# Second expert's weight split spread over four steps of the attention chain, in a fused token/attention/FFN kernel

## The chip, the cores and the metric

One NeuronCore of a Trainium2 chip runs the whole program. The metric is the device time of one execution in microseconds (us). Engines are named as in the profile: PE is TensorE (PEld its weight loads), DVE is VectorE, ACT is ScalarE, POOL is GpSimd, SP is SyncE, which here only issues DMAs.

## The reference

The input is 64 clips of 125 frames of 256 values. Three layers follow:

```
h = LN(tanh(pairs(x) @ Wd.T + bd) @ Wp.T + bp) * gamma + beta    # 62 tokens a clip
a = LN(h); q = a Wq; lat = (a Wk + a Wv) Wdown
h = h + softmax(clip(clip(q (lat Wupk)^T / 16) * decay)) (lat Wupv) Wo    # 16 heads of 16
z = LN(h); u = sigmoid(z Wu + bu); k = clip(ceil(4 u), 1, 4)
h = h + sum over i = 1..4 of [k >= i] (u / i) y[e = (s + i - 1) mod 4]
      with y[e] = relu(z W1[e] + b1[e]) W2[e] + b2[e]    # 4 experts, 256 -> 1024 -> 256
```

All four experts are computed for every token, and each token's gate weighs them (the weight may be 0).

## The kernel before

**Tiles and steps.** Two clips make a tile of 124 rows: 32 tiles, 16 pairs. A hand-written software pipeline runs steps s = 0 to 39 (LAST_STEP, L38). In step s the tile s-4 is at its scores and softmax, tile s-5 at its output projection and layer norm, tile s-6 at the transposes that make x2, the input of the experts. Every engine has a function `step(s)` that issues its instructions in a fixed order, and each engine runs its own list in order; semaphores join them.

**Products.** Each matrix operand is split into a high part (fp32r, made by ScalarE) and a low part (the rest, made by VectorE or GpSimd), and `split_product` (L991) makes three matmuls of them (L992 to L994). So expert weights need such a split too: ScalarE copies one of 8 parts (128x512) of `we_raw` to `we_hi` (`split_we`, L624, L626), GpSimd subtracts and writes `we_lo` (L492, L494).

**The attention chain of a step.** TensorE: scores (L1101), transposes of xn2 (L1111). VectorE: clip (L883). GpSimd: decay (L516). VectorE: `row_max` (L910), shift by it (L916), both from and to SBUF. ScalarE: exp (L681). Beside these, ScalarE copies pT (L664), inv_T (L668) and in odd steps q_sb (L672); VectorE scales the heads of tile s-5 (L865), ScalarE makes oT_hi (L685), GpSimd oT_lo (L525), and TensorE does the output projection with it (at_sum, L1202). Then VectorE adds it to the residual and takes statistics, GpSimd the reciprocal root (L537, L539), VectorE makes xn2 (L966). In odd steps GpSimd also computes the pair's root (L529, L531) and VectorE xn (L939), and ScalarE makes k_exp (L712), which the next step's scores read.

**Expert units.** The work of the experts is a list of units (`UNITS`, L49). A unit of a pair is 12 first-layer matmuls (two blocks of 128 hidden columns), a relu and high copy on ScalarE (L612, L618), a low part on VectorE (`ffn_lo`, L795) and 12 second-layer matmuls. Four such units finish one entry n of `SEQ`, a pair of one expert. Steps before DENSE = 29 hold two units (ua, ud), steps from DENSE on four (ua to ud); what is left runs in a linear loop after step 39. `SEQ` (L42 to L48) takes `_ahead` = 11 pairs of expert 0 first, then pairs of expert 1 and 0 in turn, then whole chunks of four tiles for the rest. All pair entries share one PSUM bank for their output, so the second layer of the next entry waits for `y_added`, which `add_output(n)` (L798, L806) signals when VectorE has added entry n to the residual. In dense steps it stands in the middle of VectorE's step (L941, L942), behind row_inv and xn, for the entry that ua finishes.

**Expert 1's weights.** `we_raw`, `we_hi1` and `we_lo1` lie over the front end's buffers, so SP issues their load in step Y_END = 26, once y_sum has reached 32 (L412 to L414). ScalarE and GpSimd split four parts at the very end of step 27 and four at the end of step 28 (L734 to L738, L548 to L550), and the first unit of expert 1 is ub of step 29. SP loads expert 2's weights at step 29 when all eight parts are split (L419 to L421) and reads pairs of x2 back for expert 1 (`load_pair`, L391).

Of the kernel before, what the change touches and what calls it, by code (L numbers as in the profile page):

```python
# [30 lines left out]
PARTS = 8  # L31
# [5 lines left out]
DENSE = Y_END + 3  # L37
# [4 lines left out]
_ahead = (DENSE - 7) // 2  # L42
# [77 lines left out]
def build(nc, xT, wdT, bdT, wpT, bp, gamma, beta, wq_in, wkT, wvT, wo_in, wdown_in, wupk_in, wupv_in,  # L120
          w12, b1T_in, b2, wu, bu, c_ident, c_decay, c_headmask, c_gate, out):
    ctx = ExitStack()
    with ctx:
# [190 lines left out]

        def turn_pair(s):
            return (s - 2) // 2 if s % 2 == 0 and 0 <= (s - 2) // 2 < PAIRS else None
# [36 lines left out]
        def _(sp):  # L353
# [45 lines left out]
            def step(s):  # L399
                for p in range(3, PAIRS):  # L400
                    if x_pair(s + 1) == p:
                        load_x(p)
                if s == 5:
                    sp.wait_ge(we0_lo_ok, PARTS // 2)
                    sp.dma_start(we_raw0, w12[0, :, WCOLS:]).then_inc(ld_we0, 16)
                p = (s - 7) // 2
                if s % 2 and 0 <= p < PAIRS:
                    sp.wait_ge(x2_lo_ok, 2 * (p + 1))
                    cols = slice(PC * (p % 2), PC * (p % 2 + 1))
                    for i, t in enumerate((x2_hi[0], x2_lo[0])):  # L410
                        sp.dma_start(x2_dram[p // 2, i, :, :, cols], t[:, :, cols].bitcast(F32)).then_inc(x2_stored[p % 2], 16)
                if s == Y_END:  # L412
                    sp.wait_ge(y_sum, TILES)
                    load_second(1)  # L414
                    sp.dma_start(b2_b[:, :, :].rearrange("p e d -> p (e d)"), b2.partition_broadcast(P)).then_inc(ld_b2, 16)
                for q in range(EARLY):
                    if s == (DENSE - 2 if q < 2 else DENSE - 3 + 2 * q):
                        load_pair(q)
                if s == DENSE:  # L419
                    sp.wait_ge(we_lo_ok, PARTS)  # L420
                    load_second(2)  # L421
# [37 lines left out]
        def _(pool):  # L459
# [32 lines left out]
            def split_we(e, i):  # L492
                pool.wait_ge(we_hi_ok, PARTS * (e - 1) + i + 1)
# [3 lines left out]
            def step(s):  # L497
# [16 lines left out]
                if tile_in(n4):  # L514
                    pool.wait_ge(clip_ok, n4 + 1)
                    nc.gpsimd.tensor_tensor(probs[:, n4 % 2, :, 0:S], probs[:, n4 % 2, :, 0:S],  # L516
                                            decay[:, :].unsqueeze(1).broadcast_to([P, HEADS, S]), ALU.mult).then_inc(decay_ok, 1)
                for t in y_tiles(s)[:2]:
# [4 lines left out]
                if tile_in(n5):  # L523
                    pool.wait_ge(oT_hi_ok, n5 + 1)
                    nc.gpsimd.tensor_tensor(oT_lo[:, :, :], oT[:, :, :], oT_hi[:, :, :].bitcast(F32), ALU.subtract).then_inc(oT_lo_ok, 1)  # L525
                p = norm_pair(s)
# [21 lines left out]
                if s in (DENSE - 2, DENSE - 1):  # L548
                    for i in range(4 * (s - DENSE + 2), 4 * (s - DENSE + 2) + 4):
                        split_we(1, i)  # L550
# [8 lines left out]
        def _(act):  # L559
# [64 lines left out]
            def split_we(e, i):  # L624
                act.wait_ge(ld_we[2 * i // PARTS], 16 * e)
                nc.scalar.activation(we_hi[e % 2][:, part(i)], we_raw[:, part(i)], ACT.Copy).then_inc(we_hi_ok, 1)  # L626

            def step(s):
# [28 lines left out]
                if tile_in(n5):  # L657
# [10 lines left out]
                    nc.scalar.activation(inv_T[:, :, :], ps_inv, ACT.Copy).then_inc(inv_T_ok, 1)  # L668
                if lat_pair(s) is not None:
# [12 lines left out]
                if tile_in(n5):  # L682
                    act.wait_ge(oT_ok, n5 + 1)
                    after(act, at_sum, n5)
                    nc.scalar.activation(oT_hi[:, :, :], oT[:, :, :], ACT.Copy).then_inc(oT_hi_ok, 1)  # L685
                hidden(turned[1])
# [47 lines left out]
                if s in (DENSE - 2, DENSE - 1):  # L734
                    if s == DENSE - 2:
                        act.wait_ge(y_sum, TILES)
                    for i in range(4 * (s - DENSE + 2), 4 * (s - DENSE + 2) + 4):
                        split_we(1, i)  # L738
# [20 lines left out]
        def _(dve):  # L759
# [107 lines left out]
            def step(s):  # L867
# [34 lines left out]
                if s < DENSE and s % 2 == 0 and s >= 10:  # L902
                    add_output((s - 10) // 2)
                y_center(y0)
# [36 lines left out]
                if s >= DENSE:  # L941
                    add_output(unit(ua)[0])  # L942
# [34 lines left out]

            for i in range(LINEAR + 1, len(UNITS)):
# [296 lines left out]
```

## Time and profile before

| | |
|---|---|
| runs | 1132.72, 1132.96, 1134.41 us; median 1132.96 |
| profiled execution, own time | 1135.17 us |
| profiled execution, span | 1133.0 us, 22258 instructions |
| TensorE clock granted, mean | 0.979 of 2.4 GHz |
| busy: PE, DVE, ACT, POOL | 94%, 56%, 55%, 26% of the span |

The profile shows one execution by the chip's profiler; times run from the start of its span. Busy PE is modelled from pipelined matmuls. A row of the timeline gives start, duration, engine, line, operation, operands and, in brackets, the idle time of the engine before it with what ended it. A row of busy time by stretch gives start:end, length, then busy time (and number of instructions) of PE, PEld, DVE, ACT and POOL, the granted TensorE clock, the DMA share and GB/s; a clock of 1.00 is 2.4 GHz and 0.50 is 1.2 GHz.

### The profile page before, as it was taken

To read this page: it belongs to the slowest core of one execution; us is meant where nothing else is said; L and a number is where in the kernel's file an instruction comes from. 1 tells how busy PE (TensorE), PEld (TensorE's weight loads), DVE (VectorE), ACT (ScalarE), POOL (GpSimd) and SP (SyncE) were. 2 spreads that over 40 slices of the span, in tenths; PEclk is the share of its full clock that TensorE was granted. 3 is DMA by queue.
4 is the path that set the end of the run, shared out by engine and by line. 5 is a ranking of instruction groups with operands and counts; after the bars stand their busy time and mean duration, and the time that the engine had idled before them with its cause. 6 is when DMAs were issued, how large, how long until landed. Compare 5 with 4: busy or idle time off the path is not lost.

```text
span 1133.0 us, 22258 instructions
## 1 busy us (share of the span) xinstructions
PE 1065.4 (94%) x8920; PEld 989.9 (87%) x8920; DVE 630.5 (56%) x1311; ACT 626.5 (55%) x1303; POOL 299.1 (26%) x353
## 2 busy tenths in 40 slices
PE   4978689999999999789999999999999999999997
PEld 4867689999999998689989999999999999999997
DVE  2545558777777778667665323324555465334333
ACT  3454567777767666666665554444444444444443
POOL 3565544555555543442221000100000000000000
PEclk9998889999999999899999999999999999999999
DMA  5202100111111002121101111122111211113211
GB/s 174 77 19 74 37 13 26 37 38 38 37 38 37 19 20 97 52 100 31 37 21 36 55 44 65 37 111 72 37 36 37 73 36 37 55 55 86 78 55 36
DMA packets 29370, 58.50 MB, mean 52 GB/s; under 512 B 3410, under 2 KB 19540, under 8 KB 28244
## 3 DMA queue, kind: packets, MB, share of 16 engines
q1 hardware_dynamic: 29268, 57.09, 15.6%
q8 instruction: 71, 1.16, 0.4%
q14 instruction: 31, 0.25, 0.1%
HBM read 44.89 MB, written 12.19 MB: 50 GB/s over the span
## 4 chain that ended last, share of the span: by engine, by line
PE 78%; DVE 8%; POOL 6%; ACT 4%; issue 3%; DMA 0%; SPq 0%; ACTq 0%; DVEq 0%; POOLq 0%
PE psum L992 24%; PE psum L993 23%; PE psum L994 23%; PE psum L1101 2%; DVE probs L916 2%; DVE row_max L910 1%; PE psum L1138 1%; POOL probs L516 1%; DVE fh_lo L795 1%; POOL oT_lo L525 1%; POOL we_lo L494 1%; PE psum L1111 1%; PE psum L1169 1%; POOL x_lo L470 1%; POOL we_lo L489 1%
## 5 line engine op out<-in xcount | busy, mean ns | idle before, releaser
L795 DVE TENSOR_TENSOR fh_lo<-psum,fh_hi 128x496 fp32r<-128x496 f32 x256 | 172.4, 674 | 337.0 <-ACT fh_hi L618 337.0
L992 PE MATMUL psum<-we_hi,fh_hi 128*128 128x256 f32 x1024 | 290.5, 284 | 6.0 <-DVE fh_lo L795 3.2
L993 PE MATMUL psum<-we_lo,fh_hi 128*128 128x256 f32 x1024 | 289.1, 282 | 0.0
L994 PE MATMUL psum<-we_hi,fh_lo 128*128 128x256 f32 x1024 | 288.9, 282 | 0.0
L614 ACT ACTIVATE psum<-psum,b1T 128x496 f32<-128x496 f32 x168 | 108.9, 648 | 244.5 <-PE psum L994 244.5
L992 PE MATMUL psum<-x_hi,we_hi 128*128 128x248 f32 (+1 forms) x688 | 231.5, 337 | 0.6 <-DVE fh_lo L795 0.6
L993 PE MATMUL psum<-x_lo,we_hi 128*128 128x248 f32 (+1 forms) x688 | 228.8, 333 | 0.0
L994 PE MATMUL psum<-x_hi,we_lo 128*128 128x248 f32 (+1 forms) x688 | 228.4, 332 | 0.0
L992 PEld LDWEIGHTS psum<-we_hi,fh_hi 128*128 128x128 f32 x1024 | 194.6, 190 | 15.3 <-DVE fh_lo L795 4.7
L993 PEld LDWEIGHTS psum<-we_lo,fh_hi 128*128 128x128 f32 x1024 | 194.5, 190 | 6.0
L994 PEld LDWEIGHTS psum<-we_hi,fh_lo 128*128 128x128 f32 x1024 | 195.0, 190 | 0.0
L618 ACT ACTIVATE fh_hi<-psum 128x496 fp32r<-128x496 f32 x256 | 150.4, 588 | 8.2
L994 PEld LDWEIGHTS psum<-x_hi,we_lo 128*128 128x128 f32 x688 | 130.3, 189 | 13.0
L992 PEld LDWEIGHTS psum<-x_hi,we_hi 128*128 128x128 f32 x688 | 130.8, 190 | 7.4 <-DVE fh_lo L795 1.0
L993 PEld LDWEIGHTS psum<-x_lo,we_hi 128*128 128x128 f32 x688 | 130.9, 190 | 6.2
L612 ACT ACTIVATE psum<-psum,b1T 128x248 f32<-128x248 f32 x176 | 70.5, 441 | 102.4 <-PE psum L994 102.2
L494 POOL TENSOR_TENSOR we_lo<-we_raw,we_hi 128x512 fp32r<-128x512 f32 x24 | 30.7, 1291 | 308.7 <-ACT we_hi L626 308.7
L992 PE MATMUL psum<-x_hi,wdT_hi 128*128 128x248 f32 x256 | 76.0, 297 | 20.4 <-POOL x_lo L470 12.7
L516 POOL TENSOR_TENSOR probs<-probs,decay 128x992 f32<-128x992 f32 x32 | 74.7, 2334 | 42.3 <-DVE probs L883 42.3
L484 POOL TENSOR_TENSOR hT_lo<-hT,hT_hi 128x248 fp32r<-128x248 f32 x64 | 54.9, 859 | 101.2 <-ACT hT_hi L600 100.7
L993 PE MATMUL psum<-x_lo,wdT_hi 128*128 128x248 f32 x256 | 74.6, 292 | 0.0
L994 PE MATMUL psum<-x_hi,wdT_lo 128*128 128x248 f32 x256 | 74.4, 291 | 0.0
(141 smaller groups left out, 1828.3 us busy)
## 6 DMA issues: line engine op xcount, KB each, us to landing
x_hi<-x_spill SPq DMA_DIRECT2D x21, 496.0 KB, 3.5
x_lo<-x_spill SPq DMA_DIRECT2D x21, 496.0 KB, 4.4
x_raw<-in_xT_dram SPq DMA_DIRECT2D x16, 496.0 KB, 3.5
we_raw<-in_w_dram SPq DMA_DIRECT2D x6, 1024.0 KB, 7.7
x_spill<-x_hi SPq DMA_DIRECT2D x16, 248.0 KB, 2.5
x_spill<-x_lo SPq DMA_DIRECT2D x16, 248.0 KB, 2.7
out_dram<-resid SPq DMA_DIRECT2D x16, 192.0 KB
resid<-in_w_dram SPq DMA_DIRECT2D x2, 1024.0 KB, 6.9
```

The costliest lines, as they stand in the source:

```text
L484: nc.gpsimd.tensor_tensor(hT_lo[:, p % 2, g, :, 0:S], hT[:, gi % 2, :].rearrange("p (b t) -> p b t", t=S), hT_hi[:, p % 2, g, :, 0:S].bitc ...
L494: nc.gpsimd.tensor_tensor(we_lo[e % 2][:, part(i)], we_raw[:, part(i)], we_hi[e % 2][:, part(i)].bitcast(F32), ALU.subtract).then_inc(we_l ...
L516: nc.gpsimd.tensor_tensor(probs[:, n4 % 2, :, 0:S], probs[:, n4 % 2, :, 0:S], decay[:, :].unsqueeze(1).broadcast_to([P, HEADS, S]), ALU.mu ...
L612: last = nc.scalar.activation(ps_f(i)[:, PC * g:PC * (g + 1)], ps_f(i)[:, PC * g:PC * (g + 1)], ACT.Relu, bias=b1T[:, col:col + 1])
L614: last = nc.scalar.activation(ps_f(i), ps_f(i), ACT.Relu, bias=b1T[:, col:col + 1])
L618: nc.scalar.activation(fh_hi[:, i % SLOTS, :, 0:S], ps_f_clips(i), ACT.Copy).then_inc(f_hi_ok, 1)
L795: nc.vector.tensor_tensor(fh_lo[:, i % SLOTS, :, 0:S], ps_f_clips(i), fh_hi[:, i % SLOTS, :, 0:S].bitcast(F32), ALU.subtract).then_inc(f_l ...
L916: nc.vector.tensor_tensor(probs[:, n4 % 2, :, 0:S], probs[:, n4 % 2, :, 0:S], row_max[:, :].unsqueeze(2).broadcast_to([P, HEADS, S]), ALU. ...
L992: nc.tensor.matmul(dst, lhs_hi, rhs_hi, start=first, stop=False)
L993: nc.tensor.matmul(dst, lhs_hi, rhs_lo, start=False, stop=False)
L994: return nc.tensor.matmul(dst, lhs_lo, rhs_hi, start=False, stop=last)
L1101: last = nc.tensor.matmul(ps_sc[HALF * clip:HALF * (clip + 1), odd, m, :, :].rearrange("p h k -> p (h k)"), q_sb[rows, m, 2 * (n4 % 2) + c ...
```

## The change

DENSE becomes Y_END + 4 = 30, and with it `_ahead` 12, DENSE_UNIT 45 (from 43) and LINEAR 84 (from 86): step 29 holds two units, and two more units run in the linear loop. The eight parts of expert 1 are split two a step in steps 27 to 30: on ScalarE the first behind inv_T and the second behind oT_hi, on GpSimd the first behind the decay and the second behind oT_lo. In dense steps the output addition stands ahead of `ffn_lo(ua)` and is for the entry before ua's, which the step before finished.

```diff
--- before.py
+++ after.py
@@ -34,12 +34,12 @@
 FAST = 7
 GROUPS = KF * PAIRS
 Y_END = TILES - FAST + 1
-DENSE = Y_END + 3
+DENSE = Y_END + 4
 LAST_STEP = TILES + 7
 EARLY = 6
 
 
-_ahead = (DENSE - 7) // 2
+_ahead = (DENSE - 6) // 2
 SEQ = [(0, True, p) for p in range(_ahead)]
 for _i in range(PAIRS - _ahead):
     SEQ += [(1, True, _i), (0, True, _ahead + _i)]
@@ -312,6 +312,11 @@
         def lat_pair(s):
             return (s - 3) // 2 if s % 2 and 0 <= (s - 3) // 2 < PAIRS else None
 
+        def we1_parts(s):
+
+            i = 2 * (s - Y_END - 1)
+            return (i, i + 1) if 0 <= i < PARTS else (None, None)
+
         def turn_pair(s):
             return (s - 2) // 2 if s % 2 == 0 and 0 <= (s - 2) // 2 < PAIRS else None
 
@@ -416,7 +421,7 @@
                 for q in range(EARLY):
                     if s == (DENSE - 2 if q < 2 else DENSE - 3 + 2 * q):
                         load_pair(q)
-                if s == DENSE:
+                if s == DENSE + 1:
                     sp.wait_ge(we_lo_ok, PARTS)
                     load_second(2)
 
@@ -490,6 +495,8 @@
                                         ALU.subtract).then_inc(we0_lo_ok, 1)
 
             def split_we(e, i):
+                if i is None:
+                    return
                 pool.wait_ge(we_hi_ok, PARTS * (e - 1) + i + 1)
                 nc.gpsimd.tensor_tensor(we_lo[e % 2][:, part(i)], we_raw[:, part(i)], we_hi[e % 2][:, part(i)].bitcast(F32),
                                         ALU.subtract).then_inc(we_lo_ok, 1)
@@ -515,6 +522,7 @@
                     pool.wait_ge(clip_ok, n4 + 1)
                     nc.gpsimd.tensor_tensor(probs[:, n4 % 2, :, 0:S], probs[:, n4 % 2, :, 0:S],
                                             decay[:, :].unsqueeze(1).broadcast_to([P, HEADS, S]), ALU.mult).then_inc(decay_ok, 1)
+                split_we(1, we1_parts(s)[0])
                 for t in y_tiles(s)[:2]:
                     if t is not None:
                         y_norm(t)
@@ -523,6 +531,7 @@
                 if tile_in(n5):
                     pool.wait_ge(oT_hi_ok, n5 + 1)
                     nc.gpsimd.tensor_tensor(oT_lo[:, :, :], oT[:, :, :], oT_hi[:, :, :].bitcast(F32), ALU.subtract).then_inc(oT_lo_ok, 1)
+                split_we(1, we1_parts(s)[1])
                 p = norm_pair(s)
                 if p is not None:
                     pool.wait_ge(h0_mv_ok, 2 * p + 2)
@@ -545,9 +554,6 @@
                 if 6 <= s < 8:
                     for i in range(PARTS // 2 + 2 * (s - 6), PARTS // 2 + 2 * (s - 6) + 2):
                         split_we0(i)
-                if s in (DENSE - 2, DENSE - 1):
-                    for i in range(4 * (s - DENSE + 2), 4 * (s - DENSE + 2) + 4):
-                        split_we(1, i)
 
             for s in range(LAST_STEP + 1):
                 step(s)
@@ -622,6 +628,8 @@
                 nc.scalar.activation(we_hi[0][:, part(i)], we_raw0[:, part(i % (PARTS // 2))], ACT.Copy).then_inc(we0_hi_ok, 1)
 
             def split_we(e, i):
+                if i is None:
+                    return
                 act.wait_ge(ld_we[2 * i // PARTS], 16 * e)
                 nc.scalar.activation(we_hi[e % 2][:, part(i)], we_raw[:, part(i)], ACT.Copy).then_inc(we_hi_ok, 1)
 
@@ -666,6 +674,9 @@
                     act.wait_ge(inv_turned, n5 + 1)
                     after(act, oT_ok, n5)
                     nc.scalar.activation(inv_T[:, :, :], ps_inv, ACT.Copy).then_inc(inv_T_ok, 1)
+                if s == Y_END + 1:
+                    act.wait_ge(y_sum, TILES)
+                split_we(1, we1_parts(s)[0])
                 if lat_pair(s) is not None:
                     act.wait_ge(q_sum, lat_pair(s) + 1)
                     after(act, sc_sum, min(n4 + 1, TILES))
@@ -683,6 +694,7 @@
                     act.wait_ge(oT_ok, n5 + 1)
                     after(act, at_sum, n5)
                     nc.scalar.activation(oT_hi[:, :, :], oT[:, :, :], ACT.Copy).then_inc(oT_hi_ok, 1)
+                split_we(1, we1_parts(s)[1])
                 hidden(turned[1])
                 if s == 0:
                     split_wd(3)
@@ -731,11 +743,6 @@
                 if 6 <= s < 8:
                     for i in range(PARTS // 2 + 2 * (s - 6), PARTS // 2 + 2 * (s - 6) + 2):
                         split_we0(i)
-                if s in (DENSE - 2, DENSE - 1):
-                    if s == DENSE - 2:
-                        act.wait_ge(y_sum, TILES)
-                    for i in range(4 * (s - DENSE + 2), 4 * (s - DENSE + 2) + 4):
-                        split_we(1, i)
 
             split_wd(0)
             split_wd(1)
@@ -901,6 +908,8 @@
                                             xnT_hi[:, :, :].rearrange("p k (b t) -> p k b t", t=S).bitcast(F32), ALU.subtract).then_inc(xnT_lo_ok, 1)
                 if s < DENSE and s % 2 == 0 and s >= 10:
                     add_output((s - 10) // 2)
+                if s >= DENSE:
+                    add_output(unit(ua)[0] - 1)
                 y_center(y0)
                 ffn_lo(ua)
                 y_scale(y0)
@@ -938,8 +947,6 @@
                     for j in range(2):
                         nc.vector.tensor_scalar(xn[:, j, :], tile_rows(2 * p + j), h0_mv[:, j, 0:1], h0_rstd[:, j:j + 1],
                                                 ALU.subtract, ALU.mult).then_inc(xn_ok, 1)
-                if s >= DENSE:
-                    add_output(unit(ua)[0])
                 y_center(ym)
                 if tile_in(n5):
                     dve.wait_ge(at_sum, n5 + 1)
@@ -975,6 +982,7 @@
             for s in range(LAST_STEP + 1):
                 step(s)
 
+            add_output(unit(LINEAR)[0] - 1)
             for i in range(LINEAR + 1, len(UNITS)):
                 n, e, pair, c, f = unit(i)
                 if f == 2 and n >= PAIR_SEQ:
```

## Rows read from the trace of the kernel before

**Rows 1.** The page, part 4: shares of the chain that ended last, by engine.

```profile
PE 78%; DVE 8%; POOL 6%; ACT 4%; issue 3%; DMA 0%; SPq 0%; ACTq 0%; DVEq 0%; POOLq 0%
```

**Rows 2.** Busy time by stretch: steps 27 to 31, and a piece of the linear loop.

```profile
448.06:462.72 14.66, 12.86 (x140) 11.62 (x139) 11.46 (x29) 10.52 (x24) 4.79 (x6) 1.00 0.55 189
462.72:482.14 19.42, 12.64 (x122) 11.16 (x121) 11.62 (x25) 9.74 (x24) 8.91 (x8) 0.82 0.00 1
482.14:504.28 22.14, 19.01 (x188) 17.29 (x187) 12.88 (x29) 16.37 (x37) 9.78 (x10) 1.00 0.33 119
504.28:520.86 16.58, 16.10 (x170) 15.05 (x169) 12.70 (x28) 10.66 (x26) 3.97 (x4) 1.00 0.13 33
520.86:539.50 18.64, 18.38 (x188) 17.21 (x187) 12.61 (x27) 13.12 (x30) 4.80 (x6) 1.00 0.09 29
...
640.00:700.00 60.00, 59.88 (x420) 55.87 (x420) 19.35 (x37) 30.31 (x56) 4.66 (x4) 1.00 0.15 52
```

**Rows 3.** Timeline of TensorE: matmuls with idle time before them.

```profile
459.01 0.39 PE L992 MATMUL psum<-wo_hi,oT_hi 128*128 128x256 f32 x1 [1.64 <-POOL oT_lo L525]
...
476.78 0.58 PE L992 MATMUL psum<-wo_hi,oT_hi 128*128 128x256 f32 x1 [5.41 <-POOL oT_lo L525]
...
519.23 0.39 PE L992 MATMUL psum<-we_hi,fh_hi 128*128 128x256 f32 x1 [0.48 <-DVE fh_lo L795]
```

**Rows 4.** Timeline of GpSimd, steps 27 and 28.

```profile
451.47 2.33 POOL L516 TENSOR_TENSOR probs<-probs,decay 128x992 f32<-128x992 f32 x1 [3.62 <-DVE probs L883]
458.23 0.72 POOL L525 TENSOR_TENSOR oT_lo<-oT,oT_hi 128x256 fp32r<-128x256 f32 x1 [4.43 <-ACT oT_hi L685]
...
464.84 5.01 POOL L494 TENSOR_TENSOR we_lo<-we_raw,we_hi 128x512 fp32r<-128x512 f32 x4 [2.13 <-ACT we_hi L626]
469.81 2.30 POOL L516 TENSOR_TENSOR probs<-probs,decay 128x992 f32<-128x992 f32 x1
```

**Rows 5.** Timeline of ScalarE in step 27; expert 2's first part, both engines.

```profile
454.57 0.62 ACT L672 ACTIVATE q_sb<-psum 128x496 f32<-128x496 f32 x1
...
459.73 2.37 ACT L712 ACTIVATE k_exp<-psum,headmask 128x496 f32<-128x496 f32 x4
...
667.95 0.62 ACT L626 ACTIVATE we_hi<-we_raw 128x512 fp32r<-128x512 f32 x1
...
668.65 1.29 POOL L494 TENSOR_TENSOR we_lo<-we_raw,we_hi 128x512 fp32r<-128x512 f32 x1 [49.91 <-ACT we_hi L626]
```

**Rows 6.** Timeline of VectorE: shift and xn2 of step 27, additions of step 29.

```profile
455.29 1.19 DVE L916 TENSOR_TENSOR probs<-probs,row_max 128x992 f32<-128x992 f32 x1
...
462.75 0.41 DVE L966 TENSOR_SCALAR xn<-resid,h_mv,h_rstd 128x256 f32<-128x256 f32 x1 [0.71 <-POOL h_rstd L539]
...
498.67 0.87 DVE L806 SCALAR_TENSOR_TENSOR resid<-psum,w_gate,resid 128x256 f32<-128x256 f32 x2
```

**Rows 7.** SP's issue of expert 1's load, and its landing time in us.

```profile
443.10 0.33 SPq L388 DMA_DIRECT2D we_raw<-in_w_dram  x1
...
we_raw<-in_w_dram SPq DMA_DIRECT2D x2, 1024.0 KB, 6.7
```

**Rows 8.** Expert 3's part and the bias addition; all of L816 (ns min/median/max).

```profile
785.30 1.29 POOL L494 TENSOR_TENSOR we_lo<-we_raw,we_hi 128x512 fp32r<-128x512 f32 x1 [40.33 <-ACT we_hi L626]
785.33 1.54 DVE L816 SCALAR_TENSOR_TENSOR resid<-b_b,w_gate,resid 128x256 f32<-128x256 f32 x1
...
L816 DVE SCALAR_TENSOR_TENSOR resid<-b_b,w_gate,resid x128: 471/476/1551, 774.2 to 1114.6; 128x256 f32<-128x256 f32 x128
```

**Rows 9.** Busy time by stretch after two waits, and TensorE's matmul after one.

```profile
459.01:462.72 3.71, 3.71 (x31) 3.58 (x31) 2.13 (x8) 3.04 (x7) 1.68 (x4) 1.00 0.00 0
476.78:482.14 5.36, 5.36 (x31) 5.24 (x31) 3.14 (x14) 0.85 (x4) 0.91 (x2) 0.65 0.00 0
...
157.60:161.30 3.70, 3.68 (x17) 3.68 (x18) 1.73 (x7) 0.87 (x4) 0.74 (x2) 0.50 0.01 2
...
157.62 0.58 PE L992 MATMUL psum<-wo_hi,oT_hi 128*128 128x256 f32 x1 [3.09 <-POOL oT_lo L525]
```

## Prediction

> **What bounds the kernel now.** I read the page first: TensorE makes 78% of the chain that ended last, and VectorE, GpSimd and ScalarE come in only as short links [rows 1]. The change touches expert 1's weights and steps 27 to 39 alone, so the second view was the busy time step by step, each step cut at its score matmuls (L1101) [rows 2]. There the reader sees two kinds. The dense steps 30 and 31 are TensorE's own: busy 16.10 of 16.58 us and 18.38 of 18.64. The linear end is too: 59.88 of 60. Step 27 is bound by the attention chain instead: 12.86 busy of 14.66. Steps 28 and 29 stand out: 19.42 us with 12.64 busy, and 22.14 where the next dense step of the same kind (31) takes 18.64.
>
> The third view, TensorE's own waits, says what ended the idle time [rows 3]: the output projection waits for GpSimd's oT_lo (L525), 1.64 us in step 27, 5.41 in step 28. GpSimd's rows say why [rows 4]: at the end of step 27 it runs four parts of the weight split in a row (5.01 us), so that step 28's decay multiplication starts at 469.81, where in step 27 it started at 451.47, 3.4 us into its step. Step 28 begins at 462.72, so its decay is 3.7 us later in its step than step 27's. It heads the chain decay, row_max, shift (L916), exp, oT_hi, oT_lo. The same four parts come again between steps 28 and 29.
>
> **The change part by part.** The sum is made against the profiled execution: its own time is 1135.17 us, its span 1133.0; the median of the runs is 1132.96. I carry the difference in us over to that median.
>
> *The eight parts leave the ends of steps 27 and 28.* Steps 27, 28 and 29 become non-dense steps without a block of four in front. I price each by step 27, the one that had none: 14.66.
>
> *Step 29 is no longer dense.* Two units (of 12 first-layer and 12 second-layer matmuls) leave it and come back in the linear end. Their price is the busy time of the dense odd step 31 less that of the non-dense odd step 27: 18.38 - 12.86 = 5.5 us, and nothing hides it there, as TensorE is full. The dense steps keep four units each and their order on TensorE, so that they cost what they cost.
>
> *Each part's place.* One part is 0.62 us on ScalarE and 1.29 on GpSimd [rows 5], 5.01 for four in a row [rows 4]. The first part of a step stands on GpSimd between decay and oT_lo, where it sat idle 4.43 us in step 27 [rows 4]: covered, if it can start. On ScalarE it follows inv_T, with only q_sb (0.62) between it and the exp in odd steps; both are over by 455.9, and the exp waits for the shift until 456.48 [rows 5, 6]. The second part stands after oT_lo. In odd steps the rstd of norm_pair comes behind it on GpSimd, so xn (L939), h1 and at last xn2 (L966, at 462.75 [rows 6]) are one GpSimd part, 1.25 us, later. The next score matmuls take 1.0 us of TensorE before xn2's transposes are due, and xn2 would be ready 1.8 us into the step instead of 0.5: TensorE is held by at most 0.8. Step 28 absorbs most of that in its waits for the chain; step 30 is full, so I charge 0.8 there. k_exp moves by one ScalarE part, 0.6 us, and was done at 462.10, 0.6 before its reader in step 28 [rows 5]: zero, with 0.6 as the other bound.
>
> *The output addition first in dense steps.* Two instructions of VectorE (L806), 0.87 us together [rows 6], move from behind row_inv to before ffn_lo(ua), where VectorE waits for fh_hi anyhow. Only in step 29 was TensorE held by it, and step 29 is priced above. The 0.48 us in which TensorE waits for fh_lo in a dense step [rows 3] comes from h1's chain and stays. Zero; bound by 0.2 us a step either way if that idle time were gone.
>
> *DMA queue.* The loads of w12 for expert 1 stay where they were, issued from 443.10 on and landed 6.7 us later at the median [rows 7]; the first part wants them at 454.57. Were they late, ScalarE would hold the exp behind them; 4 us of room exclude that. x2's pair loads wait for a later first layer, by less than a step, and their data are wanted three steps on. Expert 2's load is two steps later and wanted only in the linear end. Zero.
>
> Sum so far: steps 27 to 30 took 14.66 + 19.42 + 22.14 + 16.58 = 72.8. After: 3 x 14.66 + 16.58 + 0.8 = 61.4, and 5.5 elsewhere: 66.9. A gain of 5.9 us, if nothing new waits and the clock stays at 2.4 GHz throughout.
>
> **What the first part meets.** ScalarE's next instruction after inv_T started at 454.57 in step 27, and from a part's start on ScalarE to its partner's start on GpSimd it takes 668.65 - 667.95 = 0.70 us [rows 5]. So GpSimd starts the part at 455.27. VectorE starts the shift at 455.29 [rows 6]. Both hang on the same fh_hi, so the lead of some 20 ns is the same in every step. What such a tie does is in the trace [rows 8]: expert 3's part starts at 785.30, the bias addition (two SBUF inputs, L816) at 785.33, and that one takes 1.54 us where its median is 0.476: it stood for 1.07 us. Whoever is first keeps the other out. The Trainium skill (SBUF — State Buffer, Who interferes with whom) has it so: a VectorE instruction with two SBUF inputs contends with a GpSimd one that reads SBUF, and the first holds the port for its whole instruction; by that rule too the order alone decides, and the trace agrees (1.54 against 0.48).
>
> The cost of the tie is between 0 (VectorE first; GpSimd's part then ends by 456.48 + 1.29 = 457.8, before oT_lo starts at 458.23) and 1.07 us a step. The lead I work out is nearest to the 30 ns of the L816 row, so I take 1.07, on the critical chain, in steps 27, 28 and 29: 3.2 us. In step 30 TensorE has work in front and hides it.
>
> **The clock.** After the 5.41 us wait the granted clock was 0.65 on average until the next step, and the work that took 3.71 us in step 27 took 5.36: a fall from 2.4 to 1.2 GHz for part of it costs 1.65 [rows 9]. After 1.64 us of waiting in step 27 it stayed at 1.00. After 3.09 us (up to 157.62) it was 0.50, which is 1.2 GHz. With the shift late, the waits before the output projection are 1.64 + 1.07 = 2.7 us in steps 27 and 29, and in step 28, which has about 1.9 us less to do than step 27 (12.64 less 1.65 is 11.0, against 12.86), some 3.9. Between the waits of 1.64 and 3.09 no row of this wait stands; 2.7 is nearer to the upper, so I take a fall in each: 3 x 1.65 = 4.95, between none and 3 x 3.71 (the whole of each tail at half clock). Of the 0.8 us in step 30 nothing is left then, since the slower tail of step 29 gives xn2 its time.
>
> Sum: +5.9 + 0.8 - 3.2 - 4.95 = -1.45. The forecast is 1132.96 + 1.45 = **1134.4 us**; its own range is 1132 to 1136.5.
>
> **The rivals.**
> *B, faster: VectorE wins the tie.* The parts wait for the shift instead and are hidden. Step 28's wait is then about 2.8 us, one fall: 5.9 - 1.65 = 4.25 gained, 1128.7; without any fall 1127.1. For it: the lead is 20 ns by rows of other instructions, and no part has ever stood behind inv_T. Against: all eight such starts of L816 behind a part of expert 3 went GpSimd's way.
> *C, slower.* As the forecast, but the clock falls before the wait is over, so that the whole tail (output projection, second and first layer) of steps 27 to 29 runs at 1.2 GHz. I price each fall at 2.9, between 1.65 and 3.71: 3 x 1.25 = 3.75 more, 1138.2. It is over 0.2% slower as soon as the three cost 1.9 each. For it: after the wait of 3.09 us the clock was at 0.50 for all of the 3.70 us that follow [rows 9]. Against: the same work after the longest wait of all, 5.41, had a mean of 0.65.
> *D, mixed.* The tie is decided differently from step to step, one or two blocked: about 1131.5.
>
> **How the numbers follow.** 0.2% is 2.3 us, about what a measurement of this kernel can tell from no change. Forecast 0.43 (of it 0.04 faster, 0.28 within, 0.11 slower); B 0.32 (0.30 and 0.02); C 0.17 (0.03 within, 0.14 slower); D 0.08 (0.03 and 0.05). Together faster 0.37, the same 0.38, slower 0.25. The range reaches from B with half its fall, 1127.5, to most of C, 1137.5.
>
> **What would show it.** Right: L494 in steps 27 to 30 starts 10 to 30 ns before L916, and L916 takes 2.2 to 2.3 us where it took 1.19; TensorE waits 2.5 to 3 us for oT_lo in steps 27 and 29; granted clock below 1 after them; steps of 16 to 18 us. The linear end is two units, 5.5 us, longer. Wrong: L916 still 1.19 and L494 stretched to some 2.3 (B); a step 28 of 14 to 15 us at full clock; or dense steps that change their length, which would say that the output addition mattered.

## The result, and the profile after

The kernel after takes 1128.66 us at the median of eight runs (1127.63 to 1130.91), the kernel before 1133.39 in eight (1132.72 to 1135.84): ratio 0.9957, 95% interval 0.9945 to 0.9969. That is 4.7 us faster. The forecast was 1134.4, with 1132 to 1136.5 as its own range; the measured time lies below that, and close to rival B's 1128.7. The profiled execution's own time is 1127.63 us, its span 1125.4.

I read the steps first, cut at their score matmuls as in [rows 2]: five steps, then the same piece of the linear end (start:end, length, busy time of PE, PEld, DVE, ACT and POOL, granted clock, DMA share, GB/s).

```profile
445.10:459.77 14.67, 12.87 (x139) 11.63 (x138) 10.90 (x26) 11.54 (x26) 7.49 (x6) 1.00 0.56 191
459.77:475.69 15.92, 12.33 (x122) 11.01 (x121) 12.18 (x29) 9.01 (x22) 8.40 (x8) 0.89 0.00 1
475.69:490.37 14.68, 12.87 (x139) 11.63 (x139) 9.45 (x18) 11.54 (x26) 7.49 (x6) 1.00 0.11 36
490.37:507.69 17.32, 16.16 (x169) 15.06 (x168) 13.73 (x32) 13.17 (x31) 8.46 (x8) 1.00 0.01 1
507.69:526.28 18.59, 18.15 (x187) 17.10 (x186) 12.78 (x27) 13.11 (x30) 4.80 (x6) 1.00 0.30 96
640.00:700.00 60.00, 59.88 (x406) 55.30 (x406) 17.97 (x32) 29.79 (x52) 5.14 (x4) 1.00 0.15 52
```

Against [rows 2] the reader is to see: steps 27 to 29 went from 14.66 + 19.42 + 22.14 to 14.67 + 15.92 + 14.68, 10.95 us less. Step 30 grew from 16.58 to 17.32. From step 31 to the end of the span it is 617.75 us (1125.44 - 507.69) where it was 612.16 (1133.02 - 520.86), 5.6 more: the two units. Together -10.95 + 0.74 + 5.59 = -4.6 us. The two spans differ by 7.6; the other 3.0 lie ahead of step 27 (it starts at 445.10 here and at 448.06 before), in code that the change doesn't touch. In the thirteen profiled kernels of this study that start lies between 445.1 and 449.5, so below I also give the stretch **from step 27's start to the span's end**: 684.95 us before, 680.34 after. It is read from one profiled execution of each kernel, but it repeats well: the part of it behind step 30 is 617.7 to 617.8 us in the seven other kernels that share the later dense step and the place of the addition. The start of step 27 goes with the time that the clock stood at 1.2 GHz ahead of it: 34.1 us in three kernels (start at 445.1 to 446.4), 37.5 in five (447.4 to 448.2), 41.0 in five (448.8 to 449.5). Why that time differs, no run shows.

What TensorE waits for, beside [rows 3]: the start of the output projection in steps 27, 28 and 29, and of xn2's transposes in steps 28 and 30.

```profile
456.05 0.39 PE L1000 MATMUL psum<-wo_hi,oT_hi 128*128 128x256 f32 x1 [1.64 <-POOL oT_lo L533]
461.50 0.44 PE L1119 MATMUL psum<-ident_sb,xn 128*128 128x128 f32 x2 [0.66 <-DVE xn L973]
470.45 0.39 PE L1000 MATMUL psum<-wo_hi,oT_hi 128*128 128x256 f32 x1 [2.82 <-POOL oT_lo L533]
...
486.65 0.39 PE L1000 MATMUL psum<-wo_hi,oT_hi 128*128 128x256 f32 x1 [1.65 <-POOL oT_lo L533]
492.10 0.44 PE L1119 MATMUL psum<-ident_sb,xn 128*128 128x128 f32 x2 [0.66 <-DVE xn L973]
```

The wait of 5.41 is 2.82, and those of 1.64 stayed. So the shift (`probs<-probs,row_max`) was not held up, and the rows of the tie say why: VectorE, then ScalarE, then GpSimd in step 27.

```profile
451.12 1.18 DVE L919 TENSOR_REDUCE row_max<-probs 128x16 f32<-128x992 f32 x1
452.33 1.19 DVE L925 TENSOR_TENSOR probs<-probs,row_max 128x992 f32<-128x992 f32 x1
```

```profile
451.34 0.41 ACT L676 ACTIVATE inv_T<-psum 128x256 f32<-128x256 f32 x1
451.60 0.66 ACT L634 ACTIVATE we_hi<-we_raw 128x512 fp32r<-128x512 f32 x1
452.12 0.61 ACT L683 ACTIVATE q_sb<-psum 128x496 f32<-128x496 f32 x1
```

```profile
452.33 2.33 POOL L501 TENSOR_TENSOR we_lo<-we_raw,we_hi 128x512 fp32r<-128x512 f32 x1 [1.49 <-ACT we_hi L634]
455.28 0.72 POOL L533 TENSOR_TENSOR oT_lo<-oT,oT_hi 128x256 fp32r<-128x256 f32 x1 [0.61 <-ACT oT_hi L696]
455.96 1.29 POOL L501 TENSOR_TENSOR we_lo<-we_raw,we_hi 128x512 fp32r<-128x512 f32 x1
```

Both start at 452.33; in the trace's nanoseconds the part is behind the shift by 7, 8, 5 and 8 ns in steps 27 to 30. The shift keeps its 1.19 us and the part takes 2.33 instead of 1.29. GpSimd is still idle for 0.61 us ahead of oT_lo, so it costs nothing. ScalarE's copy took 0.66 us here, where the row that I had used gave 0.62 [rows 5]. From the copy's start to the part's start it is 0.73 us and not 0.70; from the copy's start to the shift's it stayed at about 0.72. The longer copy alone turned the order.

The clock after the three waits, beside [rows 9]; the third row is the stretch in which the trace has it low.

```profile
456.05:459.77 3.72, 3.72 (x30) 3.59 (x30) 1.57 (x5) 3.54 (x9) 2.05 (x3) 1.00 0.00 0
470.45:475.69 5.24, 5.24 (x31) 5.11 (x31) 3.43 (x15) 1.35 (x6) 2.10 (x3) 0.67 0.00 0
471.09:474.51 3.42, 3.42 (x18) 3.42 (x18) 2.07 (x8) 0.73 (x4) 1.47 (x3) 0.50 0.00 0
486.65:490.37 3.72, 3.72 (x30) 3.59 (x31) 1.57 (x5) 3.53 (x9) 2.04 (x3) 1.00 0.00 0
```

After 1.64 us idle the clock stays at 2.4 GHz; after 2.82 it falls 0.64 us into the work, to 1.2 GHz for 3.42 us. The Trainium skill (TensorE: Matmul & The Clock Gate, What's actually happening) names two states of the clock, 1.2 and 2.4 GHz, with no value seen between them; the trace agrees, as the mean of 0.67 is 0.50 for 3.42 us and 1.00 for the rest. The fall is no accident of this one execution: e4, e7, e9 and e10 below have the same wait (2.80 to 2.83 us) and a fall of 3.4 us each.

### The profile page after: what moved, and what is told of

The parts are those of the page before. It is cut to its first block, busy times and chain, and to the rows that moved or that the text cites. A ratio compares the mean times of both kernels' runs of the same rounds, so it can differ in the third digit from the quotient of the medians.

```text
span 1125.4 us, 22258 instructions
## 1 busy us (share of the span) xinstructions
PE 1062.4 (94%) x8920; PEld 987.4 (88%) x8920; DVE 630.2 (56%) x1311; ACT 626.8 (56%) x1303; POOL 302.2 (27%) x353
## 4 chain that ended last, share of the span: by engine, by line
PE 79%; DVE 8%; POOL 5%; ACT 3%; issue 3%; DMA 0%; SPq 0%; ACTq 0%; DVEq 0%; POOLq 0%
PE psum L1000 24%; PE psum L1001 24%; PE psum L1002 24%; PE psum L1109 2%; DVE probs L925 2%; DVE row_max L919 1%; DVE fh_lo L802 1%; PE psum L1146 1%; POOL oT_lo L533 1%; PE psum L1119 1%; PE psum L1177 1%; POOL probs L523 1%; POOL x_lo L475 1%; ACT fh_hi L624 1%; POOL we_lo L494 1%
## 5 line engine op out<-in xcount | busy, mean ns | idle before, releaser
L501 POOL TENSOR_TENSOR we_lo<-we_raw,we_hi 128x512 fp32r<-128x512 f32 x24 | 35.1, 1462 | 314.6 <-ACT we_hi L634 314.6
```

The source lines that it names most:

```text
L501: nc.gpsimd.tensor_tensor(we_lo[e % 2][:, part(i)], we_raw[:, part(i)], we_hi[e % 2][:, part(i)].bitcast(F32), ALU.subtract).then_inc(we_l ...
```

## The experiments

Line numbers in the rows are those of each kernel. Steps are cut as above. e1 to e4 ran beside one set of runs of the kernel before (median 1134.74), e5 to e8 beside a second (1134.68), e9 to e11 beside a third (1134.82).

**e1: GpSimd first.** ScalarE's copy of the first part goes ahead of inv_T, so the same edit wins the tie for GpSimd.

```diff
+                    if s == Y_END + 1:
+                        act.wait_ge(y_sum, TILES)
+                    split_we(1, we1_parts(s)[0])
                     act.wait_ge(inv_turned, n5 + 1)
                     after(act, oT_ok, n5)
                     nc.scalar.activation(inv_T[:, :, :], ps_inv, ACT.Copy).then_inc(inv_T_ok, 1)
-                if s == Y_END + 1:
-                    act.wait_ge(y_sum, TILES)
-                split_we(1, we1_parts(s)[0])
```

> The changed kernel with one move: ScalarE makes the first part of a step ahead of inv_T instead of behind it, so that GpSimd starts its half about 0.25 us before the shift (L925) and no longer 7 ns after it. Theory 1 (the first to start keeps the other out, and in the changed kernel VectorE was first by 7 ns): the shift takes 2.0 us instead of 1.19, the half on GpSimd 1.29 instead of 2.33, the wait before the output projection grows by 0.8 us to 2.5 in steps 27 and 29 and 3.6 in step 28, and the clock falls in one or two steps more. 0.8 x 3 + 1.5 to 3 = 4 to 5.5 us over the changed kernel, about 1133 to 1134. Theory 2 (the order does not matter, the two only overlap badly): shift 1.19, time within 1 us of the changed kernel, 1128.7.

Measured: 1135.18 us, ratio 1.0000 (0.9989 to 1.0011); from step 27 to the end 685.62, 5.3 more than after. The first rows are steps 27 to 30, the next the shift, the part and the output projection of step 27.

```profile
447.39:464.47 17.08, 14.40 (x140) 13.16 (x139) 12.60 (x30) 11.55 (x26) 7.32 (x8) 0.90 0.49 166
464.47:481.20 16.73, 12.50 (x122) 11.02 (x121) 12.18 (x26) 8.97 (x22) 6.48 (x6) 0.90 0.00 1
481.20:498.26 17.06, 14.35 (x140) 13.12 (x140) 11.31 (x23) 11.55 (x26) 7.30 (x8) 0.90 0.09 31
498.26:515.26 17.00, 16.27 (x169) 15.07 (x169) 13.31 (x29) 13.03 (x31) 6.53 (x6) 1.00 0.01 1
```

```profile
454.62 2.07 DVE L925 TENSOR_TENSOR probs<-probs,row_max 128x992 f32<-128x992 f32 x1
```

```profile
454.36 1.29 POOL L501 TENSOR_TENSOR we_lo<-we_raw,we_hi 128x512 fp32r<-128x512 f32 x1 [1.22 <-ACT we_hi L634]
```

```profile
459.23 0.55 PE L1000 MATMUL psum<-wo_hi,oT_hi 128*128 128x256 f32 x1 [2.52 <-POOL oT_lo L533]
```

The part starts 0.26 us ahead and takes 1.29; the shift stands and takes 2.07. The waits are 2.52, 3.67 and 2.54 us, and the clock falls for 3.4 us in each of the three steps (0.90 on average). This is the forecast's mechanism, a held shift, longer waits and a fall behind each, and it takes back the whole gain.

**e2: dense step moved, split as before.** Blocks of four parts at the ends of steps 27 and 28, all else as after.

```diff
-                split_we(1, we1_parts(s)[0])
...
-                split_we(1, we1_parts(s)[1])
...
+                if s in (Y_END + 1, Y_END + 2):
+                    for i in range(4 * (s - Y_END - 1), 4 * (s - Y_END - 1) + 4):
+                        split_we(1, i)
```

> Only the second half of the change: dense steps one later and the output addition first in them; the eight parts stay in blocks of four at the ends of steps 27 and 28 as before. Theory 1 (the gain is the blocks' delay that is gone): steps 28 and 29 both wait some 5.4 us for oT_lo and take about 19.4 us each, the time is the one before or up to 3 us more, 1133 to 1136. Theory 2 (the gain comes from the dense steps or the addition): below 1131.

Measured: 1137.70 us, ratio 1.0035 (1.0023 to 1.0047); steps 14.69, 19.42, 20.10, 17.02; to the end 688.94, 4.0 more than before. TensorE waits 5.41 us for oT_lo in step 28 and 5.13 in step 29, both followed by a fall. Moving the dense step alone (with the addition's new place) is a loss, a little larger than the 3 us that Theory 1 allowed: without its two units step 29 has less to do while it waits for the chain. Its step 30, with no part in it, is 17.0 and not 16.6. The rows are VectorE's clip (L883 in the kernel before) and TensorE's transposes of probs:

```profile
505.26 1.18 DVE L892 TENSOR_SCALAR probs<-psum 128x992 f32<-128x992 f32 x1
```

```profile
506.59 1.07 PE L1148 MATMUL psum<-ident_sb,probs 128*128 128x128 f32 x8 [0.23 <-DVE probs L892]
```

The clip starts 2.15 us into the step, behind the low part of the last unit of step 29; before, it started at 505.41, 1.13 us into its step. TensorE waits for it, and the transposes start 3.48 us into the step instead of 3.10. So most of the 0.4 us comes with the moved dense step itself, not with a part.

**e3: the spread within two steps, dense step unmoved.** The kernel before, with parts behind decay and behind the roots, and two at the end, in steps 27 and 28.

```diff
+                if we1_parts(s) is not None:
+                    split_we(1, we1_parts(s) + 1)
                 hidden_lo(turned[1])
...
+                if we1_parts(s) is not None:
+                    split_we(1, we1_parts(s) + 2)
+                    split_we(1, we1_parts(s) + 3)
```

> Only the first half of the change, in another form: dense steps and additions as before, the eight parts still in steps 27 and 28, but one behind decay / inv_T, one behind the roots / oT_hi and two at the end of the step. Theory 1 (what cost was four parts, 5 us, in front of the decay, where GpSimd is idle for some 3.4 us): step 28 takes 14.5 to 16 us instead of 19.4, step 29 about 19 instead of 22.1, four steps together 66 to 68 us, and the time is at or below the changed kernel's, 1126.5 to 1128.7. Theory 2 (the later dense steps are needed for the gain): 1131 or more.

Measured: 1131.19 us, ratio 0.9967 (0.9954 to 0.9981); steps 14.68, 18.19, 19.65, 16.56; to the end 681.42, 3.5 less than before. Two parts at the end of step 27 still hold the decay of step 28, and the wait is 3.93, so Theory 1's step 28 of 14.5 to 16 us was wrong. The time lies in Theory 2's range, but e10 shows that its reason is not needed. The work behind that wait:

```profile
475.52:481.94 6.42, 6.42 (x31) 6.30 (x31) 3.42 (x15) 1.34 (x6) 2.08 (x3) 0.53 0.00 1
```

It took 6.42 us, 2.7 more than the 3.71 of step 27 [rows 9], as nearly all of it ran at 1.2 GHz: the clock fell at 474.73, 0.8 us before the wait ended. One more surprise, VectorE's xn behind a part on GpSimd:

```profile
460.87 1.30 POOL L499 TENSOR_TENSOR we_lo<-we_raw,we_hi 128x512 fp32r<-128x512 f32 x1
```

```profile
460.94 1.70 DVE L952 TENSOR_SCALAR xn<-resid,h_mv,h_rstd 128x256 f32<-128x256 f32 x2 [0.84 <-POOL h_rstd L538]
```

The part started 0.07 us ahead, and the two instructions that make xn took 1.70 us together; the same two took 0.73 in step 27 of the kernel after. e4 and e8, which also have a part behind the roots, show the same in steps 27 and 29, with a lead of 0.07 us each time.

**e4: the second part behind the roots**, so that norm_pair's chain goes first.

```diff
-                split_we(1, we1_parts(s)[1])
                 p = norm_pair(s)
...
                     nc.gpsimd.tensor_tensor(h0_rstd[:, :], h0_ve[:, :], neg_half[:, :], ALU.pow).then_inc(h0_rstd_ok, 1)
+                split_we(1, we1_parts(s)[1])
```

> The changed kernel with the second part of a step behind the roots of norm_pair on GpSimd instead of ahead of them. Theory 1 (the prediction's 0.8 us: xn2 is one part, 1.25 us, late after odd steps and holds TensorE in the next): the waits of 0.66 us before xn2's transposes in steps 28 and 30 go, 0.5 to 1.3 us are gained, about 1127.8. Theory 2 (hidden anyway): the same as the changed kernel.

Measured: 1130.08 us, ratio 0.9963 (0.9949 to 0.9977); steps 14.67, 15.86, 14.67, 17.47; to the end 680.46, as after. The waits for xn2 are 0.37 us and not 0.66. In step 30 what they gave was lost again, since there the tie went the other way:

```profile
501.65 2.33 DVE L925 TENSOR_TENSOR probs<-probs,row_max 128x992 f32<-128x992 f32 x1
```

```profile
501.65 1.28 POOL L501 TENSOR_TENSOR we_lo<-we_raw,we_hi 128x512 fp32r<-128x512 f32 x1 [1.25 <-ACT we_hi L634]
```

The part is ahead by 6 ns here, and by that it keeps its 1.28 us while the shift takes 2.33; in this kernel's steps 27 to 29 it is behind by 7 to 11 ns and the shift takes 1.19. So the 0.5 to 1.3 us that Theory 1 expected did not show.

**e5: filler in step 28.** 18 matmuls whose result nobody reads, ahead of the output projection.

```diff
+                if s == Y_END + 2:
+                    pe.wait_ge(y_cent, TILES)
+                    for _ in range(18):
+                        nc.tensor.matmul(psum[:, 5, 0:D], wo_hi[:, 0, 0:P], wo_hi[:, 0, :], start=True, stop=True)
                 if tile_in(n5):
                     pe.wait_ge(oT_lo_ok, n5 + 1)
```

> The changed kernel with 18 matmuls of 128x256 more, whose result nothing reads, in TensorE's wait of 2.82 us before the output projection of step 28 (bank 5 is free there). They take about 2 us and end before oT_lo is there, so they delay nothing. Theory 1 (that wait lets the clock fall once, for 3.4 us, and costs 1.2 to 1.5 us): no fall in the middle of the kernel, step 28 takes 14.7 instead of 15.9, about 1.2 us gained. Theory 2 (the fall costs nothing, because the chain waits anyway): step 28 stays at 15.9 or the time is the same.

Measured: 1128.48 us, ratio 0.9946 (0.9933 to 0.9958); steps 14.67, 14.41, 14.67, 17.33; to the end 678.92, 1.4 less than after. Step 28, with the filler and the wait that is left:

```profile
460.91:475.32 14.41, 12.96 (x140) 11.64 (x139) 10.99 (x23) 9.02 (x22) 8.44 (x8) 1.00 0.01 1
```

```profile
468.61 2.32 PE L1208 MATMUL psum<-wo_hi 128*128 128x256 f32 x18
471.61 0.38 PE L1000 MATMUL psum<-wo_hi,oT_hi 128*128 128x256 f32 x1 [0.68 <-POOL oT_lo L533]
```

Useless work in a wait took off the fall: 15.92 - 14.41 = 1.5 us for one fall. oT_lo comes at the same place of the step (10.70 us into it, against 10.68), and the work behind it takes 3.71 us instead of 5.24. The whole time alone can't tell 1.4 us: the two intervals overlap (after has 0.9945 to 0.9969).

**e6: e1 with filler** of the same kind (13, 24 and 13 matmuls in steps 27 to 29), to part the two prices in e1.

```diff
+                if Y_END < s < DENSE:
+                    pe.wait_ge(y_cent, TILES)
+                    for _ in range(24 if s == Y_END + 2 else 13):
+                        nc.tensor.matmul(psum[:, 5, 0:D], wo_hi[:, 0, 0:P], wo_hi[:, 0, :], start=True, stop=True)
```

> e1 (GpSimd first in steps 27 to 29) with such matmuls in TensorE's wait of each of the three steps, 13, 24 and 13. Theory 1 (of e1's 5.3 us over the changed kernel in steps 27 to 30, 2.6 are the shift that stands, 0.87 a step, and the rest the clock's falls, 1.5 each): steps 27, 28 and 29 take 15.5 to 15.6, 15.2 to 15.5 and 15.5 us, steps 27 to 30 about 63.5, no fall. Theory 2 (the clock is of no account, the longer chain is all): as e1, 17 us a step.

Measured: 1130.54 us, ratio 0.9966 (0.9954 to 0.9978); steps 15.55, 15.29, 15.55, 17.48; to the end 681.62. Steps 27 to 29:

```profile
447.43:462.98 15.55, 14.41 (x152) 13.17 (x151) 11.78 (x26) 11.54 (x26) 6.44 (x6) 1.00 0.53 180
462.98:478.27 15.29, 13.67 (x145) 12.36 (x144) 11.86 (x23) 9.02 (x22) 7.37 (x8) 1.00 0.00 1
478.27:493.82 15.55, 14.40 (x153) 13.15 (x152) 11.54 (x25) 11.55 (x26) 6.43 (x6) 1.00 0.10 34
```

The held shift costs 15.55 - 14.67 = 0.88 us a step (in step 28: 15.29 - 14.41), and the falls of e1 cost 17.08 - 15.55 = 1.5, 1.4 and 1.5.

**e7: the part well ahead.** ScalarE's copy goes ahead of ua's relu, so GpSimd's part is over when the shift starts.

```diff
+                if s == Y_END + 1:
+                    act.wait_ge(y_sum, TILES)
+                split_we(1, we1_parts(s)[0])
                 ffn_hidden(ua)
```

> The changed kernel with the first part of a step made by ScalarE ahead of the relu of ua, so that GpSimd can start its half as soon as the decay is done and ends it before the shift begins. Theory 1 (in the changed kernel the half only waited, hidden): the half takes 1.29 instead of 2.33, the shift 1.19, and the time is that of the changed kernel, within 0.5 us. Theory 2 (the blocked half costs something later in the step): 1 us or more gained. ScalarE's relu of ua comes up to 0.6 us later, which could cost as much a step in the other direction.

Measured: 1130.67 us, ratio 0.9963 (0.9950 to 0.9975); steps 14.66, 15.90, 14.66, 17.32; to the end 680.32, as after. The part starts 1.5 us ahead of the shift and takes 1.29 to 1.31, the shift 1.19. Neither waits for the other, and nothing is won by it, as Theory 1 had it: in the kernel after, the overlap fell on the engine that had time.

**e8: e4, e5 and e7 together.** The diff is the three above.

> e4, e5 and e7 together: second part behind the roots, filler matmuls in step 28, first part early. If each does what it was expected to: step 28 at 14.5, steps 27 to 30 at 61 to 61.5 us, 1.2 to 1.8 us below the changed kernel, and no race between part and shift left in step 30, where e4 had one (GpSimd first by 6 ns, shift 2.3 us).

Measured: 1129.11 us, ratio 0.9951 (0.9937 to 0.9965); steps 14.68, 14.35, 14.65, 17.04; to the end 678.52. It is 0.4 us below e5, most of it in step 30, where the roots' place pays once the shift is not held.

**e9: the output addition behind ffn_lo.** In dense steps only:

```diff
-                if s >= DENSE:
-                    add_output(unit(ua)[0] - 1)
                 y_center(y0)
                 ffn_lo(ua)
+                if s >= DENSE:
+                    add_output(unit(ua)[0] - 1)
```

> The kernel after, with the output addition of dense steps placed behind ffn_lo(ua) on VectorE instead of ahead of it (the entry added is still the one before ua's, so it is not the place of the kernel before). Theory 1, the prediction's (zero, at most 0.2 us a step): VectorE has time between fh_lo and row_max, since it waits for the decay there in steps 30 and 31 anyhow; the step lengths 30 to 39 agree with the kernel after within 0.1 us each, whole time within 1 us of 1128.7. Theory 2 (the place matters): the two additions of 0.87 us no longer lie in the wait for fh_hi, so the second layer of the next entry, which waits for them in the one PSUM bank, comes late, or row_max and the chain do; TensorE waits up to 0.6 us more in each of ten dense steps, 3 to 6 us in all, and the rows show waits that end in VectorE's resid L806-like addition.

Measured: 1138.9 us, ratio 1.004 (1.0027 to 1.0052); to the end 690.53, 10.2 more than after. Theory 1 fell, and Theory 2's 3 to 6 us were too few: steps 30, 32 and 34 are 0.9 us longer, and in the last three dense steps, 37 to 39, TensorE waits 1.7 us each. The rows are TensorE in steps 30 and 36 to 39.

```profile
498.73 0.35 PE L1000 MATMUL psum<-we_hi,fh_hi 128*128 128x256 f32 x1 [0.63 <-DVE resid L813]
...
603.00 0.35 PE L1000 MATMUL psum<-we_hi,fh_hi 128*128 128x256 f32 x1 [0.64 <-DVE resid L813]
...
618.61 0.36 PE L1000 MATMUL psum<-we_hi,fh_hi 128*128 128x256 f32 x1 [1.66 <-DVE fh_lo L802]
631.73 0.36 PE L1000 MATMUL psum<-we_hi,fh_hi 128*128 128x256 f32 x1 [1.72 <-DVE resid L813]
644.86 0.36 PE L1000 MATMUL psum<-we_hi,fh_hi 128*128 128x256 f32 x1 [1.68 <-DVE fh_lo L802]
```

That the addition is for free is thus a matter of its place by one instruction: ahead of ffn_lo it lies in the wait for fh_hi; behind it, the second layer waits.

**e10: three parts a step, dense step unmoved.** This is the kernel before with the eight parts spread over steps 27 to 29, three, three and two; step 29 stays dense, and the output addition keeps its old place. The first part is early as in e7, the second is held on GpSimd until the shift is done, the third goes behind the roots.

```diff
+            i = 3 * (s - Y_END - 1)
+            return [i + k if 0 <= i + k < PARTS and i >= 0 else None for k in range(3)]
...
+                split_we(1, we1_parts(s)[0])
+                if we1_parts(s)[1] is not None:
+                    pool.wait_ge(shift_ok, n4 + 1)
+                split_we(1, we1_parts(s)[1])
...
+                split_we(1, we1_parts(s)[2])
```

> Step 29 stays dense as in the kernel before (so the two units aren't moved to the linear loop), and the eight parts are spread three, three and two over steps 27, 28 and 29: the first early on ScalarE, ahead of the relu of ua, behind the decay on GpSimd; the second behind inv_T, on GpSimd held until the shift is done; the third behind oT_hi and, on GpSimd, behind h0_rstd. Theory (room in the gaps, nothing of the dense move needed): steps 27 and 28 as in the early-part run, 14.7 and 15.9 us, step 29 about 19.4 (before's 22.14 less the 2.6 us of the block), step 30 about 16.6; sum about 66.5, which stands against 62.6 + 5.5 = 68.1 of the kernel after: 1.5 us faster than after, 1127. Rival (the middle part is in the way): held until the shift's end, it runs from 1.15 us behind the shift's start to 2.45 and then oT_lo waits behind it, up to 0.8 us in each of steps 27 to 29, and with the longer waits one or two falls of the clock more, at 1.5 us each; sum 68.5 to 71, no faster than after.

Measured: 1128.99 us, ratio 0.9948 (0.9936 to 0.9961); to the end 678.08, 2.3 less than after. (The intervals of the whole times overlap here too; the 2.3 us are read from the profiles.) Steps 27 to 30:

```profile
448.78:463.45 14.67, 12.87 (x139) 11.62 (x138) 12.14 (x28) 12.07 (x27) 7.72 (x8) 1.00 0.56 192
463.45:479.31 15.86, 12.54 (x121) 11.02 (x120) 11.82 (x27) 9.54 (x23) 8.60 (x9) 0.89 0.00 1
479.31:498.10 18.79, 18.48 (x187) 17.16 (x186) 13.17 (x29) 15.49 (x35) 7.36 (x8) 1.00 0.39 140
498.10:514.68 16.58, 16.10 (x169) 15.06 (x168) 12.37 (x28) 10.67 (x26) 4.00 (x4) 1.00 0.13 33
```

The dense step 29 is TensorE's own again, 18.48 of 18.79, and hides the chain. The sum is 65.90, against 62.59 + 5.59 for after. The rival fell: in step 27 GpSimd is still idle 0.39 us ahead of oT_lo with both parts in front of it, and the wait in step 28 stayed at 2.80.

**e11: e10 with e5's filler.**

> The three-parts kernel with the 18 filler matmuls ahead of step 28's output projection, which took 1.5 us off that step when they stood in the kernel after. Theory: the same 1.5 us, step 28 at 14.4 us, no granted clock below 1 between steps 27 and 31, sum of steps 27 to 30 about 65. Rival: if the middle part delays oT_lo, the wait left in step 28 is over 1 us, and the clock falls there or in step 29 in spite of the filler; sum 67 or more.

Measured: 1126.73 us, ratio 0.9922 (0.9908 to 0.9936); steps 14.68, 14.35, 18.80, 16.58, no clock below 1.00 in them; to the end 676.64. This is the fastest of the study, 8.3 us below before and 3.7 below after by the stretch from step 27. Its interval lies clear of that of the kernel after (0.9945 to 0.9969).

## Why the prediction was wrong, and where it was right

The direction was wrong: no change was forecast as likeliest, and the kernel is faster by 0.43%.

**The step that failed is "What the first part meets".** I took GpSimd to start 20 ns ahead of the shift, from one row of a part of expert 2: 0.62 us for the copy, 0.70 from ScalarE's start to GpSimd's [rows 5]. Behind inv_T the copy took 0.65 to 0.66 us, GpSimd came 5 to 8 ns behind the shift in all four steps, and VectorE kept what I had given to GpSimd. The term that missed is the 0.70 us from ScalarE's start to GpSimd's: it was 0.73 in all four steps. Some 25 ns decided between two outcomes that lie 5 us apart. With it went the 3.2 us for held shifts (measured: none) and two of the three falls (measured: one, in step 28). The prediction said that the lead came from rows of other instructions and gave B a chance of 0.32; but it took an order from single rows of another place, where a lead of 20 ns is less than such rows differ (0.62 against 0.66 us for the same copy). B's 1128.7 comes close to the measured 1128.66 with some luck: it has one fall at 1.65 us, and the later step 30 at 0.8, a little more than was measured for either, and it counts from a median of 1132.96 where eight runs gave 1133.39. B's condition, VectorE first and the parts hidden, is what the rows show. (The wide range's lower end is a slip: B with half its fall would be 1127.9, not 1127.5.)

**The mechanism behind it was right, by e1.** With GpSimd first the kernel is no faster than before (ratio 1.0000). Its sizes: the held shift 0.88 us a step (forecast 1.07, as the part there leads by 0.26 us), 1.13 with a lead of 6 ns (e4); waits 2.52, 3.67, 2.54 (2.7, 3.9, 2.7); a fall in each, at 1.4 to 1.5 us (forecast 1.65; by e6). From step 27 on, e1 is 0.7 us above before; the sum had 1.45. Rival C's condition, a clock that falls before the wait is over so that the whole tail runs at 1.2 GHz, came in none of e1's three steps. It nearly came in e3, behind a wait of 3.93 us, and cost 2.7 us there (C had 2.9); as the forecast itself had a wait of 3.9 in step 28, C was nearer than e1 alone suggests. The rule of the Trainium skill (SBUF — State Buffer, Who interferes with whom), "Issue order, not op shape, decides who blocks", holds on both sides: 2.33 us for the shift with the part 6 ns ahead, 2.33 for the part with the shift 7 ns ahead.

**The parts' places.** Steps 27 and 29 at 14.66: measured 14.67 and 14.68. Step 28's wait in case B, about 2.8: 2.82, with one fall at 1.5. The blocks of four were worth the most: e2 keeps them and loses 4.0 us, and the spread of the parts gives 8.6 on top of it (688.94 - 680.34).

**The units.** 5.5 us in the linear end: 5.59. But that this price need not be paid I didn't see; e10 keeps step 29 dense and is 2.3 us faster.

**xn2 late in step 30.** 0.8 forecast, 0.74 measured. The wait of 0.66 us is in the rows. But e2, without the parts in the chain, is 0.44 us over before in step 30 too, by the late clip, so the term's size agrees better than its cause; only some 0.3 us is certain to be the parts'. That a step after a non-dense one starts with a later clip was put at nothing ("they cost what they cost").

**Output addition, k_exp, DMA at zero.** Steps 31 to 34 are within 0.05 us of before, and no such wait is in the rows. The cover that I named for the addition, the wait for fh_hi, is real, and e9 shows what it hides: 0.9 us in steps 30, 32 and 34 and more at the end, where I had bounded the place by 0.2 a step.

## What to carry to other kernels

When two engines that can hold each other up start closer together by your sum than your rows differ (here 20 ns, against 0.62 to 0.66 us for one and the same copy), don't forecast an order: price both, or move one of them so far that the order is certain (e7 costs nothing). A block of helper work at the end of a step, on an engine that heads the next step's chain, delays that chain, and the longer wait can cost a longer fall of the clock as well (step 28: 19.42 us with the block, 15.92 without); spread it where the engine waits anyhow, and leave full steps where they cover the chain (e10). Judge a local change by the stretch that it touches: what ran ahead of step 27 varied by 4 us between profiled executions though its code is unchanged, nearly as much as the change was worth.

## What the runs showed of the hardware that was not expected

- The order at a tie was decided by nanoseconds: the shift led by 3 to 11 ns in fifteen starts (four of after, one of e3, three of e4, four of e5, three of e9) and kept its 1.19 us each time; the part led by 6 ns once (e4, step 30) and kept its 1.28. In none were both slowed.
- A copy of 128x512 from SBUF on ScalarE took 0.65 to 0.66 us right behind inv_T in all 24 cases and 0.64 to 0.65 right behind pT (8 cases), where behind every other instruction, some of which read PSUM too, it took 0.61 to 0.63. What makes the difference is not shown.
- A held VectorE instruction with a lead of 0.26 us against it took 0.88 us more, with 6 ns 1.13: it stands for the rest of the other's time, less about 0.15 us.
- VectorE's xn, with one tensor input in SBUF, was held by a part that started 0.07 us ahead (1.70 us for two instead of 0.73; e3, e4 and e8). The Trainium skill (SBUF — State Buffer, Who interferes with whom) counts this kind of instruction among those that can take the shared port; e3 agrees.
- 18 matmuls on data that nobody needs, in a wait of 2.8 us, kept the clock at 2.4 GHz and were worth 1.5 us (e5).
